# Gates applied in the expert stages, sums on VectorE, and a new order of work in mixing

### What does this kernel compute?

```python
x = x + attention(layernorm(x))
x = x + ffn(layernorm(x))
x = x + time_mixing(layernorm(x))
x = x + ffn(layernorm(x))

scores = x @ Wr.T + br
w = softmax(scores)
idx = top_k(scores + biases_N, 2)
val = take_along_axis(w, idx)
val = val / sum(val)
h = x @ Wl1 + bl1          # per expert, 512 wide
y = (silu(h[..., :256]) * h[..., 256:]) @ Wl2 + bl2
out = sum over the two chosen experts of val * y
```

### What was edited?

- A queue row has one more word: the difference of the two chosen scores. The gates are no longer computed when the expert stage is planned.
- In an expert stage VectorE makes the sign (plus or minus a half) of each row, ScalarE takes the tanh of half the signed difference, and VectorE multiplies the biased, halved result by 1 + tanh in a second pass. The down bias is halved once.
- Nothing is weighed after the results come back. The sums in mixing are made by VectorE; GpSimd has only scatters there, and no clears between them.
- In mixing the scales of the next batch come between the two scans; the router's choice comes ahead of the sums, and these and their moments ahead of the moments of the new residual. TensorE's ranks come after the projections.
- In the last pass one addition over four tiles takes the place of four multiply-adds.

```diff
--- before.py
+++ after.py
@@ -23,7 +23,7 @@
-ROW_W = D + 2
+ROW_W = D + 3
...
@@ -513,7 +507,8 @@
...
                                 hffn[s][c][:, j, :], None).then_inc(queued[s][c], 16)
-                            space(at, BT * TOPK)
+                            if spread:
+                                space(at, BT * TOPK)
             def experts(f):
...
@@ -557,34 +552,9 @@
...
             experts(FIRST)
-            def combine(c, b, s):
-
-                pool.wait_ge(x_loaded[c], b * 16 + 16 * BATCH)
-                pool.wait_ge(weighted[c], b)
-                y = back_x[c].rearrange("p (j k) d -> p j k d", k=TOPK)
-                total = xsum[s][c]
-                nc.gpsimd.tensor_tensor(total[:], xin[c][:], y[:, :, 0, :], ALU.add).then_inc(first_added[c], 1)
-                pool.wait_ge(first_added[c], b)
-                nc.gpsimd.tensor_tensor(total[:], total[:], y[:, :, 1, :], ALU.add).then_inc(xsum_ready[c], 1)
-
-            def sums(b, s):
-                for c in range(HALVES):
-                    pool.wait_ge(summed[c], b - 2)
-                    pool.sem_inc(place_taken, 1)
-                    combine(c, b, s)
-
-            for b in (1, 2):
-                for c in range(HALVES):
-                    combine(c, b, b % 2)
-            sums(3, 1)
-            with pool.Fori(0, 2) as n:
-                sums(n * 2 + 4, 0)
-                scatter(n * 2 + (1 + BATCH), 1)
-                sums(n * 2 + 5, 1)
-                scatter(n * 2 + (2 + BATCH), 0)
-            sums(BATCH, 0)
-            for b in range(BATCH - 3, BATCH + 1):
-                scatter(b + BATCH, b % 2)
+            with pool.Fori(0, BATCH // 2) as n:
+                scatter(n * 2 + (1 + BATCH), 1, spread=False)
+                scatter(n * 2 + (2 + BATCH), 0, spread=False)
...
@@ -690,17 +660,17 @@
...
-            def plan(f):
-                if f == FIRST:
-                    act.wait_ge(weights_in, 16 * len(WEIGHTS))
-                    nc.scalar.activation(exp_decay[:], ch_sb[:, V_DECAY:V_DECAY + 1], ACT.Exp)
-                act.wait_ge(gate_in, f + 1)
-                nc.scalar.activation(small_a, small_a, ACT.Exp).then_inc(gate_exp, 1)
+            def decay():
+                act.wait_ge(weights_in, 16 * len(WEIGHTS))
+                nc.scalar.activation(exp_decay[:], ch_sb[:, V_DECAY:V_DECAY + 1], ACT.Exp).then_inc(decay_ready, 1)
             def experts(f):
                 def silu_up(t, i):
                     act.wait_ge(bias_ready, done(f, t))
+                    act.wait_ge(side_ready, done(f, t))
+                    for h in range(XPARTS):
+                        nc.scalar.activation(share[i % SLOTS][:, h:h + 1], side[i % SLOTS][:, h:h + 1], ACT.Tanh, scale=xtile[i % SLOTS][:, h, D + 2:D + 3])
...
@@ -742,36 +712,8 @@
...
-            def weigh(y, g, done, first=0, step=1):
-
-                for at in range(first, TPC * TOPK, step):
-                    last = nc.scalar.activation(y[:, at, :], y[:, at, :], ACT.Copy, scale=g[:, at:at + 1])
-                last.then_inc(done, 1)
-
-            def weight(m):
-
-                nc.scalar.activation(gate[:].rearrange("p (j k) -> p j k", k=TOPK),
-                                     gate_all[:, bass.ds(m * BT - BT, BT), :], ACT.Copy).then_inc(gate_taken, 1)
-                act.wait_ge(gate_taken, m)
-                for c in range(HALVES):
-                    act.wait_ge(results_in[c], m * 16)
-                    weigh(back_x[c], gate[:, c * TPC * TOPK:(c + 1) * TPC * TOPK], weighted[c])
-                act.wait_ge(weighted[HALVES - 1], m)
-
-            def weight_final(n):
-
-                nc.scalar.activation(gate4[:].rearrange("p (j k) -> p j k", k=TOPK),
-                                     gate_all[:, bass.ds(n * (RING * TPC) - RING * TPC, RING * TPC), :], ACT.Copy).then_inc(gate_taken, 1)
-                act.wait_ge(gate_taken, n + BATCH)
-                for i in range(RING):
-                    act.wait_ge(final_in[i], n * 16)
-                    weigh(final_y[i], gate4[:, i * TPC * TOPK:(i + 1) * TPC * TOPK], final_weighted, 1, TOPK)
-                act.wait_ge(final_weighted, n * RING)
             def normalise_in(b, s):
-                for c in range(HALVES):
-                    inverse_deviations(c, b + BATCH, var_ready, moment, rstd, rstd_ready)
...
@@ -818,6 +760,9 @@
...
+
+            def empty_routed(b):
...
@@ -825,12 +770,15 @@
...
-            def mixing(b, s, before, routed=True, ahead=True, weighed=True):
+            def mixing(b, s, before, routed=True, ahead=True):
                 def next_sequence(c):
...
+                if ahead:
+                    for c in range(HALVES):
+                        inverse_deviations(c, b + (1 + BATCH), var_ready, moment, rstd, rstd_ready)
...
@@ -841,8 +789,8 @@
...
                 invert(b)
-                if weighed:
-                    weight(b + 2)
+                if routed:
+                    empty_routed(b - 1)
...
@@ -858,14 +806,14 @@
...
             attention(BATCH, None, None)
-            plan(FIRST)
+            decay()
             experts(FIRST)
-            act.wait_ge(gates_ready, 1)
-            weight(1)
+            nc.scalar.activation(table_there[:], ln_eps[:], ACT.Abs_reciprocal_sqrt)
+            for c in range(HALVES):
+                inverse_deviations(c, 1 + BATCH, var_ready, moment, rstd, rstd_ready)
...
                 sequence(c, 1)
-            weight(2)
...
@@ -1075,13 +1020,11 @@
...
                     keys(0, b + 1)
+                    keys(1, b + 1).then_inc(k_ready, 1)
...
                 if routed:
-                    turn_for_router(0, b + (BATCH - 1), 1 - s)
-                if ahead:
-                    keys(1, b + 1).then_inc(k_ready, 1)
-                if routed:
-                    turn_for_router(1, b + (BATCH - 1), 1 - s)
+                    for c in both:
+                        turn_for_router(c, b + (BATCH - 1), 1 - s)
...
@@ -1094,15 +1037,13 @@
...
                 if ahead:
-                    project(ps_v, 1, (0,))
-                if routed:
-                    ranks(b + (BATCH - 1))
-                if ahead:
-                    project(ps_v, 1, (1,)).then_inc(v_ready, 1)
+                    project(ps_v, 1).then_inc(v_ready, 1)
...
                     last.then_inc(r_ready, 1)
+                if routed:
+                    ranks(b + (BATCH - 1))
...
@@ -1225,7 +1166,6 @@
...
                 settle(nc.vector.tensor_tensor(biased[:], score[:], rows_sb[:, None, NE:2 * NE].to_broadcast([P, BT, NE]), ALU.add))
-                nc.vector.tensor_copy(score_all[:, bass.ds(at, BT), :], score[:])
...
@@ -1239,7 +1179,11 @@
...
                     nc.vector.tensor_copy(hffn[s][c][:, :, D + 1], top_f[:, c * TPC:(c + 1) * TPC, 1])
-                nc.vector.tensor_copy(onehot_all[:, bass.ds(at, BT), :, :], onehot[:])
+                settle(nc.vector.tensor_tensor(chosen[:], onehot[:], score[:, :, None, :].to_broadcast([P, BT, TOPK, NE]), ALU.mult))
+                settle(nc.vector.tensor_reduce(chosen_score[:], chosen[:], AX.X, ALU.add))
+                for c in both:
+                    part = chosen_score[:, c * TPC:(c + 1) * TPC, :]
+                    nc.vector.tensor_tensor(hffn[s][c][:, :, D + 2], part[:, :, 1], part[:, :, 0], ALU.subtract)
             def place(m, s):
...
                 if f == FIRST:
+                    dve.wait_ge(decay_ready, 1)
...
                     nc.vector.tensor_scalar(neg_first[:], ch_sb[:, V_FIRST:V_FIRST + 1], -1.0, None, ALU.mult)
-                settle(nc.vector.tensor_tensor(big, onehot_all[:], small_a[:, :, None, :].to_broadcast([P, TILES, TOPK, NE]), ALU.mult))
-                settle(nc.vector.tensor_reduce(gate_w[:], big, AX.X, ALU.add))
-                settle(nc.vector.tensor_tensor(gate_sum[:], gate_w[:, :, 0], gate_w[:, :, 1], ALU.add))
-                settle(nc.vector.reciprocal(gate_sum[:], gate_sum[:]))
-                nc.vector.tensor_tensor(gate_all[:], gate_w[:], gate_sum[:, :, None].to_broadcast([P, TILES, TOPK]), ALU.mult).then_inc(gates_ready, 1)
             def experts(f):
                 def place_rows(n, i):
...
@@ -1304,6 +1241,8 @@
...
                                                    xtile[slot][:, :, D], ALU.is_equal, ALU.add)
+                    nc.vector.tensor_scalar(side[slot][:], xtile[slot][:, :, D + 1], expert_all[:, bass.ds(n * STEP + i, 1)], -0.5,
+                                            ALU.is_equal, ALU.add).then_inc(side_ready, 1)
                 def take_bias(i, e):
@@ -1321,20 +1260,29 @@
...
                     dve.wait_ge(y_stored[i % SLOTS], stored_before(f, n, i))
-                    nc.vector.tensor_tensor(ytile[i % SLOTS][:], ps_y[i % 2].rearrange("p (h d) -> p h d", d=D),
-                                            down_bias_sb[:, bass.ds(e * D, D)][:, None, :].to_broadcast([P, XPARTS, D]), ALU.add).then_inc(ytile_ready, 1)
```

(90 more changed lines are left out.)

### Where does the old version spend its time?

How to read it: one execution, slowest core, us unless ns; L and a number is a source line. 1 busy time by engine, 2 the same in 40 slices (tenths; PEclk the granted TensorE clock), 3 DMA queues, 4 the chain that set the end, 5 groups by cost and what they waited for, 6 DMA issues and landing times.

```text
span 1206.0 us, 19612 instructions
## 1 busy us (share of the span) xinstructions
PE 828.3 (69%) x4462; PEld 659.4 (55%) x4463; DVE 707.6 (59%) x2518; ACT 594.7 (49%) x1656; POOL 795.0 (66%) x1131
## 2 busy tenths in 40 slices
PE   3687888866079999996256666666414998998820
PEld 1576667665068888885123333333313887887720
DVE  4597988854534444443077898878650444444437
ACT  2776777542033333332578898887411333333325
POOL 2017877866738888878311788888983787888750
PEclk9787887765589999998578778887655999999965
DMA  6022222222345555552212333311462555555439
GB/s 179 18 58 86 88 85 88 70 68 69 108 131 169 158 165 171 162 165 59 88 52 70 92 101 99 101 49 54 129 180 76 170 164 149 167 169 158 136 103 326
DMA packets 159969, 142.62 MB, mean 118 GB/s; under 512 B 17539, under 2 KB 132876, under 8 KB 159792
## 3 DMA queue, kind: packets, MB, share of 16 engines
q1 hardware_dynamic: 121744, 70.98, 21.2%
q10 hardware_dynamic: 20448, 37.23, 10.4%
q0 software_dynamic: 17728, 33.88, 8.5%
HBM read 93.47 MB, written 50.37 MB: 119 GB/s over the span
## 4 chain that ended last, share of the span: by engine, by line
PE 41%; DVE 17%; issue 13%; ACT 10%; POOL 10%; DMA 5%; ACTq 1%; another core or an unknown queue 1%; DVEq 1%; SPq 0%; POOLq 0%
PE banks L1008 16%; PE banks L1028 7%; POOL queue_dram L513 5%; PE banks L917 4%; PE banks L891 3%; POOL spacer L501 3%; DVE stats L1181 2%; PE banks L905 2%; PE banks L1063 2%; ACT hmix L613 2%; POOL result_dram L525 2%; PE banks L1064 2%; PE banks L1016 2%; PE banks L945 2%; DMA out<-xmid 1%
## 5 line engine op out<-in xcount | busy, mean ns | idle before, releaser
L513 POOL DMA_INDIRECT queue_dram<-hffn,place_i x256 | 290.5, 1135 | 165.2 <-remote 122.1
L525 POOL DMA_INDIRECT result_dram<-ytile,result_row x284 | 279.2, 983 | 118.6 <-issue 46.4
L1008 PE MATMUL banks<-xt,tile_up 128*128 128x256 f32 x1136 | 279.0, 390 | 32.6 <-DVE gated L1316 19.2
L706 ACT ACTIVATE gated<-banks,tile_bias 128x256 f32<-128x256 f32 x284 | 119.5, 473 | 287.2 <-PE banks L1008 142.3
L1008 PEld LDWEIGHTS banks<-xt,tile_up 128*128 128x128 f32 x1136 | 209.1, 194 | 63.3 <-issue 23.0
L1316 DVE SCALAR_TENSOR_TENSOR gated<-banks,tile_bias,gated 128x256 f32<-128x256 f32 x284 | 124.3, 479 | 185.5 <-issue 109.3
L501 POOL MEMSET spacer<- 128x256 f32 x540 | 183.2, 339 | 0.2
L1028 PE MATMUL banks<-wdown_sb,gated 128*128 x1136 | 150.8, 276 | 5.3 <-DVE ytile L1324 2.5
L1028 PEld LDWEIGHTS banks<-wdown_sb,gated 128*128 128x128 f32 x1136 | 138.7, 192 | 7.0 <-issue 6.8
L891 PE MATMUL banks<-k_sb,hmix 128*128 128x128 f32 x128 | 29.9, 380 | 113.3 <-ACT hmix L613 85.3
L1016 PE MATMUL banks<-k_sb,xtile 128*128 128x128 f32 x284 | 56.2, 281 | 68.8 <-DMA xtile<-queue_dram 68.8
(11 more groups left out here) (200 smaller groups left out, 1578.0 us busy)
## 6 DMA issues: line engine op xcount, KB each, us to landing
tile_up<-w_up ACTq DMA_DIRECT2D x142, 256.0 KB
xtile<-queue_dram SPq DMA_DIRECT2D x142, 130.0 KB
qkv<-result_dram SPq DMA_DIRECT2D x24, 512.0 KB, 5.6
x_dram<-xres SPq DMA_DIRECT2D x32, 256.0 KB
result_dram<-ytile,result_row POOLq DMA_INDIRECT x284
xin<-x SPq DMA_DIRECT2D x16, 256.0 KB
xold<-x SPq DMA_DIRECT2D x16, 256.0 KB
queue_dram<-hffn,place_i POOLq DMA_INDIRECT x256
```

Source lines behind the costliest of these rows:

```text
L513: nc.gpsimd.indirect_dma_start(queue_dram, bass.IndirectOffsetOnAxis(ap=place_i[s][:, at:at + 1], axis=0), hffn[s][c][:, j, :], None).then ...
L525: nc.gpsimd.indirect_dma_start(result_dram, bass.IndirectOffsetOnAxis(ap=result_row[i % SLOTS][:, h:h + 1], axis=0), ytile[i % SLOTS][:, h ...
L706: last = nc.scalar.activation(gated[i % GSLOTS][:, h, :], ps_up[i % 2][:, h, :], ACT.Silu, bias=tile_bias[i % STEP][:, h:h + 1])
L1008: last = nc.tensor.matmul(ps_up[i % 2][:, h, :], tile_up[i % WSLOTS][:, h * P:(h + 1) * P], xt[i % 2][:], start=True, stop=True)
```

### How long did it take before?

| what | us |
|---|---|
| median of 3 runs | 1209.58 (1205.14 to 1214.49) |
| the profiled execution | 1207.82 |
| its span | 1206.0 |

### What was expected?

VectorE and its chain were taken to pace mixing, GpSimd's scatters alone its end; 1209.6 - 18 - 5 - 16 - 3 + 6 = 1173.6 us, predicted as 1174 us, range 1156 to 1204.

### Faster or slower?

The kernel now needs 0.72% more time.

The changed kernel took 1218.81 us, median of 14 runs, and the kernel before 1208.09 us, median of 14. The ratio is 1.0072, with a 95% interval of 1.0047 to 1.0096: a little slower, by 0.5 to 1%. One of the 14 executions of the changed kernel took 1556.07 us; the ratio leaves it out. The profiled execution after took 1213.28 us, with a span of 1211.4 us.

A forecast was written before the change was run, and what follows sets the result against it.

The forecast's parts named there:

- 16 us for the clears: End of mixing, GpSimd alone the chain: dropping clears at 0.5 us for 48 scatters would give 24 us, counted as 16.
- The step of 3 us a batch, 18 us in all: Mixing: earlier scales and no weighing cut VectorE's wait, less sums moved to VectorE; net 3 us saved over six batches.
- Start of mixing, 5 us: Start of mixing: 5 us saved, since the first weighing and sums stood on the chain there.
- Last pass, 3 us: Final stage of the kernel: 3 us saved.
- Expert stages, 6 us charged for the gates: Expert stages: VectorE's added pass and small operation delay the result and may hold GpSimd up; 6 us lost over 142 tiles.
- The rival that was named, a table reload in each tile: Expert stages: Tanh and Silu share no ScalarE table, two reloads a tile, kernel near 1300 us; chance of slower 0.13.

### Why was the prediction wrong?

The forecast was 1174 us, and faster with a chance of 0.77. Measured were 1218.81 us, ratio 1.0072.

**The main cause.** In the changed kernel no clear of a spare tile stands between two scatters of mixing any more. GpSimd then starts them 1.26 us apart in place of 1.46 us, and while it does, waits on other engines end late: VectorE's waits for its own results up to 4.0 us (in the last batch an index search ends at 889.68 us, and the cast that waits for nothing else starts at 893.72 us), and ScalarE's copy of mixing's result up to 5.5 us after the matmuls it reads. A batch's scatters need its places, the rows' positions in the queues, and the stretch from the first to the last batch's places is the measure of mixing's pace. With the clears alone put back, the changed kernel took 1203.45 us, 0.9921 of the kernel before (0.9886 to 0.9956), and that stretch fell from 227.4 to 203.4 us. So leaving the clears out turned a gain of 0.8% into a loss of 0.7%. It is the distance and not the clear: one small clear, distance 1.27 us, left the kernel at 1.0108; four small ones, 1.45 us, brought the stretch to 205.8 us. It takes the new order of work too: the kernel before, with the same clears left out, took 1.0016 of its time (0.9977 to 1.0054), and a long wait of VectorE for its index search, 3.4 us, came in its last batch alone. That most of its scatters have ended when the next batch's choice comes would explain this; it was not tested by itself.

**The step that failed: 16 us for the clears.** The forecast priced a clear at 0.5 us of GpSimd and took 16 us for 48 of them at the end of mixing. It asked what the clear cost where it stood and not what it did for others. Even the direct part was too high: a scatter's distance fell by 0.20 us, as the idle time ahead of it rose from 0.17 to 0.30 us, so 9.6 us for 48. Some of it came, as the stretch from the last places to the first row of the second expert stage fell from 36.2 to 28.0 us. But the last places came late: the last batch took 14.5 us from its scores to its places in place of 5.2 us, and four late waits of 4.04, 1.70, 1.97 and 1.74 us are all of the difference. GpSimd stood waiting for the places of the last two batches, 6.4 and 3.4 us. From the sixth batch's places to the last scatter's end it was 76.2 us before and 76.2 us after: nothing of the 16 us was left. (The forecast also counted one scatter too many: 47 of them lie between 841.90 and 915.6 us, and the 48th ends at 917.07 us, so 1.57 us each and not 1.54.)

**The step of 3 us a batch, 18 us in all: right mechanism, too large.** With the scale of the next batch made earlier and the weighing gone, VectorE's scan was to wait less for TensorE's keys, and it did: 3.7 us in five batches where it had been 15.8 us. Where the stalls don't cover it, in the kernel with the clears back, the first five turns (from one batch's places to the next) average 31.7 us against 33.5 before, 1.8 us each. The last two give some back, 45.0 us against 44.3. First to last places gained 8.5 us, half of the 18. Two things were left out. The new order puts the sums and the moments between choice and places, so the last turn but one is 29.2 us long where it was 24.3. And GpSimd comes to its limit: with the clears back it starts 64 scatters between 706.3 and 830.1 us with no pause over 2 us, 1.93 us each, 31 us for the 16 of a batch, which is the length of a turn there. A scatter with its clear takes 1.46 us; nearly all of the rest, 29 us over the 64, is the time by which scatters are longer than their plain 0.97 us. The timeline of both engines in the changed kernel shows how:

```profile
789.31 1.22 DVE L1421 TENSOR_TENSOR rope_c<-expo,num 128x1024 f32<-128x1024 f32 x1
790.44 1.22 DVE L1423 TENSOR_TENSOR rope_c<-expo,den 128x1024 f32<-128x1024 f32 x1
790.46 4.30 POOL L507 DMA_INDIRECT queue_dram<-hffn,place_i  x1 [0.30 <-issue]
791.58 1.22 DVE L1425 TENSOR_TENSOR rope_c<-rope_c,rope_s 128x1024 f32<-128x1024 f32 x1
792.72 1.22 DVE L1427 TENSOR_TENSOR rope_c<-rope_c,expo 128x1024 f32<-128x1024 f32 x1
793.97 1.23 DVE L1430 SCALAR_TENSOR_TENSOR rope_c<-rope_s,rope_c 128x1024 f32<-128x1024 f32 x1
```

A scatter of 0.96 us is stretched to 4.30 us while VectorE runs one operation with two SBUF operands after another; it ends 0.8 us after the first pause between two of these operations, at 793.94 us. The longest scatter in mixing was 2.73 us before and 4.45 us in the kernel before without the clears; in the changed kernel it was 4.30 us without clears, 2.75 us with clears of half the width and 5.37 us with full ones. So neither the order of work nor the clears alone decides how long a scatter is held; when in such a run of operations it starts may, which is not shown. The Trainium skill, page "SBUF — State Buffer", section "SBUF: two separate sides", says that VectorE and GpSimd share a port pair that one of them holds for a whole instruction. The stretched scatter agrees with it, though it was held over three operations and into a fourth. The late waits are another thing: in the last batch VectorE runs nothing for 4.04 us while the scatters beside it take their plain 0.96 us, and with the clears back, and GpSimd no less busy, it goes on at once.

**Start of mixing, 5 us: about right.** From the last expert scatter to the first moments it was 13.2 us and became 8.9 us. **Last pass, 3 us:** 39.0 us became 37.2 us, 1.8 us less.

**Expert stages, 6 us charged for the gates: perhaps too little, not settled.** In the two profiled executions the first stage rose by 7.3 us and the second fell by 1.1 us, 487.8 us together against 481.6. But the four traces of the changed kernel with clears of some kind in mixing, which leave these stages alone, have 490.2 to 497.1 us for the two, and the kernel before without mixing's clears has 483.6 us. So 6 us is about the least that the traces show, and in the one with the full clears it is 13 us (494.8 against 481.6). Taking the gates' work out again changed the ratio from 0.9921 to 0.9892, within the intervals, and the stages took 495.5 us there, on a chip on which the kernel before was 1.4% slower.

**The rival that was named, a table reload in each tile, did not come.** The first expert stage loads ScalarE's table once and the second twice, at the start (changed kernel, ScalarE's timeline):

```profile
932.12 1.28 ACT L673 ACT_TABLE_LOAD   x1
...
933.89 1.28 ACT L676 ACT_TABLE_LOAD   x1
```

After the load for Silu at L676 tanh and Silu alternate without another. The Trainium skill, page "ScalarE: Activation LUTs", section "What ACT_TABLE_LOAD costs", gives about 1283 ns for a load; the trace's 1.28 us agrees.

With the clears back the kernel stays about 24 us above the forecast (0.9921 of 1208.09 us is 1198.5 us). In the profiled executions it is 31 us (a span of 1201.3 us, where 1206.0 less the forecast 36 is 1170), and there the terms can be told apart: 10 us are missing in the turns (8.5 us gained of 18), 18 us at the end of mixing, where the forecast took 16 us for clears that are now back and the stretch behind the last places took 38.0 us against 36.2, 7 us in the expert stages (13.2 us more where 6 were charged), and 3 us at the start of mixing and in the last pass. Against them stand 5.9 us by which attention was shorter in that execution, which no term explains.

### What carries over to other kernels?

Before a filler between two operations is taken out, ask what it keeps apart, and read the waits of all other engines with and without it; here clears of 0.33 us each took 24 us off the stretch from the first to the last places of mixing, and some 18 us off the whole kernel (a ratio of 0.9921 against 1.0072). A wait that ends long after its producer has ended is a finding of its own: look for what every such moment has in common on the engines that take no part in it. And a saving in a pipelined stage is to be traced to the last batch, where nothing follows that could hide a result that now comes later in its turn.

### What did the runs show of the hardware?

The unexpected part is how much 0.2 us of distance do. In the changed kernel with its clears back, scatters 1.46 us apart, VectorE's cast starts 0.03 us after the index search it waits for; at 1.45 us the gap is up to 0.57 us, at 1.35 us up to 1.73 us, at 1.26 us up to 4.04 us. The distance is not all: at 1.46 us the kernel before has gaps up to 0.61 us, and at 1.26 us two of eight batches of the changed kernel have none, one of them with scatters right up to it. ScalarE's copy of the second half of mixing's result, whose matmuls had ended at 733.47 us, started at 738.92 us in the changed kernel (timeline of ScalarE):

```profile
732.69 0.60 ACT L799 ACTIVATE xres<-banks 128x512 f32<-128x512 f32 x1 [1.90 <-PE banks L1037]
738.92 0.60 ACT L799 ACTIVATE xres<-banks 128x512 f32<-128x512 f32 x1 [5.63 <-remote]
```

This copy also waits for an earlier store, whose landing the trace doesn't show, so VectorE's wait for itself is the cleaner case. That the updates of the counts are what comes late, for instance behind those of the transfers, would fit all of it; it was only argued. No run here separates the transfers' own updates from whatever GpSimd does to start them.
